# A new order of work in the attention tile, and the first loads packed and reordered

**Profiler page.** The page is one execution under the profiler, slowest core; times in us unless marked ns, Lnnn a source line. Parts: engine busy times, 40 slices in busy tenths (PEclk is TensorE's granted clock), DMA queues, the critical chain, the costliest instruction groups (busy, mean ns, idle before and its releaser), DMA issues.

```text
span 410.3 us, 11913 instructions
## 1 busy us (share of the span) xinstructions
PE 364.7 (89%) x3874; PEld 309.6 (75%) x3874; DVE 282.2 (69%) x921; ACT 211.1 (51%) x546; POOL 227.2 (55%) x262
## 2 busy tenths in 40 slices
PE   7867999999999999999978688697899999998995
PEld 5645867777677776777766576686799999998984
DVE  2535578766786677766788876796656677664695
ACT  2304545676657756577655433332556666664331
POOL 1141677668766787667855374776134444444360
PEclk9979899999999999999999959999989999999999
DMA  7850111022110111011000011234443334321853
GB/s 205 276 162 11 58 57 44 16 57 57 59 25 32 55 55 55 14 41 55 14 2 2 2 66 42 105 110 153 133 148 130 127 131 121 127 94 53 304 198 128
DMA packets 26237, 36.15 MB, mean 88 GB/s; under 512 B 7024, under 2 KB 20080, under 8 KB 26192
## 3 DMA queue, kind: packets, MB, share of 16 engines
q1 hardware_dynamic: 22208, 25.59, 20.8%
q0 software_dynamic: 3408, 9.39, 6.0%
q10 hardware_dynamic: 576, 0.59, 0.5%
HBM read 22.88 MB, written 12.69 MB: 87 GB/s over the span
## 4 chain that ended last, share of the span: by engine, by line
PE 55%; DVE 23%; issue 11%; POOL 3%; DMA 3%; ACT 2%; DVEq 1%; SPq 1%; POOLq 0%
PE ps L809 21%; PE ps L577 7%; DVE smax L1374 4%; PE ps L691 4%; PE ps L678 4%; PE ps L653 3%; PE ps L586 3%; PE ps L624 3%; PE ps L925 2%; PE ps L940 2%; POOL xs_rows L495 2%; PE ps L568 2%; DMA xs<-xs_rows 2%; DVE kv_bd L1325 1%; DVE qf L1312 1%
## 5 line engine op out<-in xcount | busy, mean ns | idle before, releaser
L545 POOL DMA_INDIRECT y_rows<-e_y,out_row x39 | 37.4, 959 | 56.5 <-ACT e_y L1233 56.2
L438 POOL TENSOR_TENSOR st<-mv,eps 128x1 f32<-128x1 f32 x32 | 6.1, 190 | 64.0 <-DVE mv L1288 33.9
L495 POOL DMA_INDIRECT xs_rows<-x_send,pos x32 | 31.2, 974 | 15.5 <-issue 10.1
L472 POOL TENSOR_TENSOR sc<-sc,smax 128x1024 f32<-128x1024 f32 x16 | 31.7, 1983 | 11.3 <-DVE smax L1374 11.3
L465 POOL TENSOR_TENSOR bias_t<-alibi,key_off 128x1024 f32<-128x1024 f32 x16 | 37.8, 2362 | 0.0
L1747 DVE SCALAR_TENSOR_TENSOR e_gg<-e_th,ps 128x176 f32<-128x176 f32 x39 | 13.2, 337 | 26.6 <-ACT e_th L1222 26.5
L577 PE MATMUL ps<-wkv,xn1T 128*128 128x512 f32 x64 | 30.2, 594 | 0.5 <-ACT xn1T L1049 0.5
L809 PE MATMUL ps<-w_hi,s_xh 128*128 128x352 f32 x64 | 22.8, 356 | 7.5 <-DVE s_xl L1644 5.8
L1049 ACT ACTIVATE xn1T<-ps 128x256 f32<-128x256 f32 x16 | 6.2, 384 | 43.1 <-PE ps L568 43.1
L479 POOL TENSOR_TENSOR w_lo<-w_stage,w_hi 128x852 f32 (+1 forms) x14 | 28.0, 1999 | 0.0
L809 PE MATMUL ps<-w_hi,xh 128*128 x78 | 26.9, 345 | 0.9 <-DVE xl L1742 0.6
(11 more groups left out here) (226 smaller groups left out, 1219.0 us busy)
## 6 DMA issues: line engine op xcount, KB each, us to landing
w_stage<-in_w_ffn_dram SPq DMA_DIRECT2D x14, 426.0 KB, 3.4
xs<-xs_rows SPq DMA_DIRECT2D x39, 130.5 KB, 2.1
yg<-y_rows SPq DMA_DIRECT2D x8, 512.0 KB, 7.6
ctxT<-in_ctxT_dram SPq DMA_DIRECT2D x16, 128.0 KB, 2.1
out_dram<-x_all SPq DMA_DIRECT2D x7, 256.0 KB, 2.3
x_all<-in_x_dram SPq DMA_DIRECT2D x1, 1664.0 KB, 9.5
xs_rows<-zeros SPq DMA_DIRECT2D x9, 130.5 KB, 2.0
y_rows<-e_y,out_row POOLq DMA_INDIRECT x39, 2.4
```

The source lines that it names most:

```text
L472: nc.gpsimd.tensor_tensor(v, v, spread(smax[:, :].rearrange("p (h o) -> p h o", o=1), 2, S), ALU.subtract).then_inc(sm["sub_ready"], 1)
L495: nc.gpsimd.indirect_dma_start(out=xs_d[:, :], out_offset=bass.IndirectOffsetOnAxis(ap=pos[:, t, r:r + 1], axis=0), in_=x_send[:, t, :], i ...
L545: nc.gpsimd.indirect_dma_start(out=y_d[:, :], out_offset=bass.IndirectOffsetOnAxis(ap=out_row[:, i:i + 1], axis=0), in_=e_y[:, q, :], in_o ...
```

**Starting point.**

| | before |
|---|---|
| time, median of 3 runs | 415.7 us |
| the three runs | 1885.56, 414.26, 415.7 us |
| the profiled execution: its own time | 412.14 us |
| its span | 410.3 us |
| mean granted TensorE clock, share of full speed | 0.971 |
| PE, TensorE's matmuls, busy | 364.7 us (89%) |
| PEld, its weight loads, busy | 309.6 us (75%) |
| DVE, VectorE, busy | 282.2 us (69%) |
| POOL, GpSimd, busy | 227.2 us (55%) |
| ACT, ScalarE, busy | 211.1 us (51%) |

**Computes.**

```python
x = x + linear_attention(layernorm(x))          # elu(q)+1, elu(k)+1; numerator / denominator; Wo, bo
x = x + cross_attention(layernorm(x), ctx)      # 16 query heads on 4 key heads, alibi, mask, softmax; Wo
x = x + moe(layernorm(x))                       # router, top 2 of 8 experts, and a gated shared expert
```

**Change tried.** Every engine but SyncE gets a new order in its `body`; SyncE's loads are packed into fewer arrays (`heads`, `xw`, `xw_last`, `consts`, laid out by the host) and issued in order of use; x comes in four pieces, each waited for at the tile that is the first to need it. The constants of the routing are waited for by GpSimd in iteration 4, no longer by all engines ahead of iteration 1. GpSimd's `split_low` gets a wait of its own. The diff, cut to its core:

```diff
 # SyncE, the loads
-            sp.dma_start(own_head[:, :], a["own_head"]).then_inc(sm["heads_in"], 16)
-            sp.dma_start(block_mask[:, :], a["block_mask"]).then_inc(sm["heads_in"], 16)
+            sp.dma_start(heads[:, :], a["heads"]).then_inc(sm["heads_in"], 16)
...
-            for s in range(SEQS):
-                src = bass.AP(a["mask"].tensor, a["mask"].offset + s * S, [[0, S], [SEQS * S, TILES], [1, S]])
-                sp.dma_start(mask_u8[s * S:(s + 1) * S, :, :], src).then_inc(sm["mask_in"], 16)
-            sp.dma_start(row_head[:, :], a["row_head"]).then_inc(sm["mask_in"], 16)
-            sp.dma_start(row_half[:, :], a["row_half"]).then_inc(sm["mask_in"], 16)
+            sp.dma_start(mask_u8[:, :, :], a["mask"]).then_inc(sm["mask_in"], 16)
             sp.dma_start(ctxT[:, 0, :, :], ctx_d[:, 0, :, :]).then_inc(sm["ctx_in0"], 16)
-            sp.dma_start(xwk[:, :, :], a["xwk"]).then_inc(sm["w_cross"], 16)
-            sp.dma_start(xwv[:, :, :], a["xwv"]).then_inc(sm["w_cross"], 16)
-            sp.dma_start(xwq[:, :, :], a["xwq"]).then_inc(sm["w_cross"], 16)
-            sp.dma_start(alibi[:, :], a["alibi"]).then_inc(sm["mask_in"], 16)
-            sp.dma_start(x_all[:, 3:TILES, :], x_d[:, 3:TILES, :]).then_inc(sm["x_rest"], 16)
-            sp.dma_start(xwo[:, :, :], a["xwo"]).then_inc(sm["w_cross"], 16)
-            sp.dma_start(w_route[:, :, :], a["w_route"]).then_inc(sm["const_in"], 16)
...
-            sp.dma_start(before[:, :], a["before"]).then_inc(sm["const_in"], 16)
+            sp.dma_start(xw[:, :, :], a["xw"]).then_inc(sm["w_cross"], 16)
+            sp.dma_start(alibi[:, :], a["alibi"]).then_inc(sm["w_cross"], 16)
+            sp.dma_start(x_all[:, 3:6, :], x_d[:, 3:6, :]).then_inc(sm["x_third"], 16)
...
+            next_ctx(1, 1)
+            sp.dma_start(xw_last[:, :, :], a["xw_last"]).then_inc(sm["w_last"], 16)
+            sp.dma_start(x_all[:, 6:TILES, :], x_d[:, 6:TILES, :]).then_inc(sm["x_rest"], 16)
+            sp.dma_start(consts[:, :], a["consts"]).then_inc(sm["const_in"], 16)
 # GpSimd, body
+                if has(t, 2):
+                    rstd1(t + 2)
                 if has(t, -1):
                     score_bias(t - 1)
...
                     rstd2(t)
-                if has(t, 2):
-                    rstd1(t + 2)
                 if splits(t):
+                    pool.wait_ge(sm["ln2_done"], t + 1)
                     split_low(t - FIRST_SPLIT, 1 - q)
 # TensorE, body
                 if has(t, -1):
-                    fill_warm(t, 2)
-                if has(t, -1):
                     project_ctx(t - 1, 1 - q)
-                if has(t, 0):
-                    query_kv(t)
                 if has(t, 1):
                     transpose_x(t + 1)
                 if has(t, -1):
                     project_q2(t - 1)
                 if has(t, 0):
+                    query_kv(t)
+                if has(t, 1):
+                    project_kv(t + 1)
+                if has(t, 0):
                     fill_warm(t, 1)
                     transpose_o(t)
-                if has(t, 1):
-                    project_kv(t + 1)
-                if has(t, -4):
-                    router(t - 4)
...
                     project_q(t + 1)
+                if has(t, -4):
+                    router(t - 4)
                 if has(t, -2):
                     probs_values(t - 2, q)
                 if has(t, -1):
                     scores(t - 1, 0)
-                if has(t, -2):
-                    transpose_o2(t - 2)
-                if has(t, -1):
                     scores(t - 1, 1)
                 if has(t, 1):
                     key_value(t + 1)
+                if has(t, -2):
+                    transpose_o2(t - 2)
 # TensorE, ahead of iteration 1
-                pe.wait_ge(sm["w_cross"], 16 * W_CROSS)
-                pe.wait_ge(sm["const_in"], 16 * W_CONST)
-                pe.wait_ge(sm["consts_v"], 11)
+                pe.wait_ge(sm["w_cross"], 32)
+                pe.wait_ge(sm["consts_v"], CROSS_CONSTS)
 # ScalarE, body
+                if has(t, -1):
+                    k_block(t - 1)
                 if has(t, 1):
                     copy_xn1T(t + 1)
                 if has(t, -1):
-                    k_block(t - 1)
                     v_block(t - 1, 1 - q)
+                    scale_q2(t - 1)
                 if has(t, -2):
                     score_exp(t - 2)
-                if has(t, -1):
-                    scale_q2(t - 1)
                 if has(t, 0):
                     copy_oT(t)
-                if splits(t):
-                    split_high(t - FIRST_SPLIT, 1 - q)
...
                     ln3_norm(t - 3)
+                if splits(t):
+                    split_high(t - FIRST_SPLIT, 1 - q)
                 if has(t, -2):
                     copy_o2T(t - 2)
 # VectorE, body: the order after (routed steps left out)
+                ln1_stats(t + 2), divide(t), (cross_constants() at t = 0),
+                residual2(t - 3), ln3_stats(t - 3), negate_mean3(t - 3), k_v_bias(t + 1), k_feature(t + 1),
+                residual1(t), ln2_stats(t), ln1_norm(t + 2), keep_logits(t - 4), q_feature(t + 1),
+                scale_values(t - 2), ln2_norm(t), score_add(t - 1), score_max(t - 1), block_diagonal(t + 1)
 # VectorE, body: the order before
-                divide(t), residual2(t - 3), ln3_stats(t - 3), k_v_bias(t + 1), k_feature(t + 1),
-                negate_mean3(t - 3), keep_logits(t - 4), residual1(t), ln2_stats(t), scale_values(t - 2), ln2_norm(t),
-                q_feature(t + 1), ln1_stats(t + 2), score_add(t - 1), block_diagonal(t + 1), score_max(t - 1),
-                ln1_norm(t + 2), (cross_constants() at t = 0)
```

More of the change, by code:

```diff
@@ L49 @@
 CHOICE_COLS = sum(CHOICE_PARTS.values())
+HEAD_PARTS = {"bq": KC, "own_head": HALF, "block_mask": P, "row_head": 2, "row_half": 2}
+CONST_PARTS = {"out_rows": TILES, "spare_rows": SLOT_TILES, "rev8": NE, "not_first0": NE * (BATCHES[0][1] + 1),
+               "not_first1": NE * (BATCHES[1][1] + 1), "base": NE, "base_tile": NE, "region_row": NE, "iota_slot": SLOT_TILES, "before": P}
+X_PARTS = {0: "x_first", 1: "x_second", 3: "x_third", 6: "x_rest"}
 W_GU = 0
@@ L83, in splits, with attention_iterations @@
     return not isinstance(t, int) or 0 <= t - FIRST_SPLIT < W_PARTS
-def attention_iterations(eng, body, last, before_0, before_1):
+def attention_iterations(eng, body, last, before):
     for t in range(-1, STEADY.start):
[L91 to L94, removed]
+        if t in before:
+            before[t]()
         body(t, t % 2)
@@ L125, in build, with part @@
         quarter = sb("quarter", [P, 1])
[L126 to L133, removed]
+        consts = sb("consts", [P, sum(CONST_PARTS.values())])
+        def part(packed, parts, name):
+            at = 0
+            for other, width in parts.items():
+                if other == name:
+                    return packed[:, at:at + width]
+                at += width
+        out_rows = part(consts, CONST_PARTS, "out_rows")
+        spare_rows = part(consts, CONST_PARTS, "spare_rows")
+        rev8 = part(consts, CONST_PARTS, "rev8")
+        not_first = [part(consts, CONST_PARTS, f"not_first{b}").rearrange("p (e t) -> p e t", e=NE) for b in range(len(BATCHES))]
+        iota_slot = part(consts, CONST_PARTS, "iota_slot")
+        base = part(consts, CONST_PARTS, "base")
+        base_tile = part(consts, CONST_PARTS, "base_tile")
+        region_row = part(consts, CONST_PARTS, "region_row")
+        before = part(consts, CONST_PARTS, "before")
         ones8 = sb("ones8", [P, NE])
@@ L186, in build @@
             wq = sb_proj("wq", [P, KC, D])
-            bq1 = sb_proj("bq1", [P, KC])
             bkv = sb_proj("bkv", [P, 2 * D])
-            own_head = sb_proj("own_head", [P, HALF])
-            block_mask = sb_proj("block_mask", [P, P])
-            before = sb_proj("before", [P, P])
             mask_u8 = sb_proj("mask_u8", [P, TILES, S], U8)
@@ L222, in build @@
             bo = sb_attn("bo", [P, D])
[L223 to L228, removed]
+            xw = sb_attn("xw", [P, KC, 3 * GROUPS * DH + D])
+            xwk, xwv, xwq = xw[:, :, 0:P], xw[:, :, P:P + GROUPS * DH], xw[:, :, P + GROUPS * DH:]
+            xw_last = sb_attn("xw_last", [P, KC, D + ROUTE])
+            xwo, w_route = xw_last[:, :, 0:D], xw_last[:, :, D:]
+            heads = sb_attn("heads", [P, sum(HEAD_PARTS.values())])
+            bq1 = part(heads, HEAD_PARTS, "bq")
+            own_head = part(heads, HEAD_PARTS, "own_head")
+            block_mask = part(heads, HEAD_PARTS, "block_mask")
+            row_head = part(heads, HEAD_PARTS, "row_head")
+            row_half = part(heads, HEAD_PARTS, "row_half")
             qf = sb_attn("qf", [P, KC, P])
@@ L248, in build @@
             o2T = sb_attn("o2T", [P, KC, P])
-            w_route = sb_attn("w_route", [P, KC, ROUTE])
             xn3T = sb_attn("xn3T", [P, KC, P])
@@ L298, in build @@
```

(147 more changed lines are left out.)

8 lines of the change are left out of this document (2 added, 6 removed).

**Predicted.** The prediction took TensorE to bound the steady attention tile. From 415.7 us it took 6 us for the tiles and 5 us for the start, giving about 404.5 us, 8 times in 10 between 398.5 and 411.

**Outcome.** Run time went down by 2.8%.

| | before | after |
|---|---|---|
| time, median of 10 runs | 414.52 us | 401.38 us |
| ratio, 95% interval | | 0.9717, 0.9673 to 0.976 |
| span of the profiled execution | 410.3 us | 399.4 us |
| PE busy | 364.7 us (89%) | 364.1 us (91%) |
| mean granted TensorE clock | 0.971 | 0.973 |

The first run of the kernel before, 1885.56 us, stands outside the comparison. The ratio is that of the means over the fast runs of each kernel, so it is not quite the quotient of the medians. TensorE is busy for nearly the same time in both traces: of the 10.9 us by which the span is shorter, 10.3 us are time in which it stood still.

What follows compares the result with a forecast made beforehand.

Steps and rivals of the forecast that it cites:

- its sum: Whole kernel: 415.7 us less 6 us for the steady tiles and 5 us for the start, about 404.5 us.
- the waits for the scaled cross output and for the normalised x: Steady attention tile: TensorE's two waits, 0.6 us a tile, all a new order can take out; both expected to go.
- ScalarE's late weight copy: Steady tile: 0.91 us copy, now just ahead of the transposed cross output's copy, gives back some of the tile's gain.
- 0.4 us is left: Steady attention tile: net gain of 0.4 us a tile, over about 15 tiles, 6 us.
- the 3.08 us wait ahead of tile 1: Start: TensorE stood still 3.08 us for VectorE's constants, themselves behind the last of some thirty loads; nothing should be late.
- 5 us for packing and reordering them: Start: loads packed and in order of use leave nothing late, a gain of 5 us.
- some 2 us of slow matmuls behind it: Start, key projection to query projection: TensorE ran slower after the wait, about 2 us in all, counted in the start's gain.
- routing and experts keep their order and only move: Stages after attention: they keep their order and only shift, with no gain or loss counted.
- 11 us were counted: Attention with the start: 6 us from the steady tiles and 5 us from the start.
- 6 us were counted for fifteen: Steady attention tiles: 0.4 us a tile over about 15 tiles, 6 us.

**Why the prediction was right in its sum and wrong in four of its steps.**

**The main cause.** The kernel is 2.8% faster (414.52 to 401.38 us in the medians) because TensorE, which bounds the attention stage, stands still less there and runs fewer matmuls at the lower clock at the start: attention ends 14.27 us earlier (last query projection at 190.23 us, before 204.50). Of that 8.02 us were gained by the fifth tile, at the start, and 6.27 us in the eleven steady tiles after it. Some 3 us are lost again before the end.

**The steady tile: the waits went as foreseen, but they were not all.** The prediction was that the waits for the scaled cross output and for the normalised x are all that a new order can take out, that they go, 0.6 us a tile, that ScalarE's late weight copy gives some back, and that 0.4 us is left. A tile went from 12.98 to 12.41 us, that is 0.57 us, and with the new order alone, on the old loads, it was 12.41 us too: the loads have no part in it. Both waits did go. Two steps failed. First, what is given back is not the weight copy's: the weight load of the cross projection does wait 0.39 us a tile, but with the weight copy put back to mid-tile it still waited 0.33 us, and a tile took 12.35 us. So the copy costs 0.06 us, and the rest is the way from the transpose through ScalarE. Second, the waits were not all that could go: the two halves of the scores, with the transpose of the cross output between them, took 1.66 us before, 0.41 us of it a wait, and the halves in one piece and the transpose behind them take 1.02 us. That is 0.23 us a tile beyond the wait; why the halves are faster in one piece was not tested. A third wait, 0.1 us a tile for the score addition, went too. The three waits (0.7 us) and these 0.23 us, less the 0.3 us by which the cross projection now starts later behind the transposes ahead of it, come near the 0.57 us measured. The order of TensorE and ScalarE does not pay by itself: with VectorE and GpSimd back in their old order under it a tile took 14.79 us and the kernel 434.8 us. The reverse was not run.

**The start: the gain was foreseen, its reason was wrong.** The prediction put the 3.08 us wait ahead of tile 1 down to loads that land late, and counted 5 us for packing and reordering them: the wait and some 2 us of slow matmuls behind it. With the new loads alone the kernel took 415.7 us (0.6% over the kernel before beside it), and the wait was still 2.94 us. VectorE made the constants for which TensorE waited as the last step of its iteration 0 and came to them at 25.18 us, however early the data lay there. In the kernel before, too, VectorE was not waiting for a load there: the last one landed at about 24.8 us and VectorE used it at 24.91 us, when its own list had brought it there. The new order alone left the wait as well, since it then hung on the loads: the last one that the constants need ended a wait of VectorE at 25.67 us. Two conditions ended at about the same time, so that taking away either shows nothing. With the new loads and the constants moved up to VectorE's first division the wait was gone and the third query projection came 6.1 us earlier; 3.1 us of this is the wait, and the other 3 us the slow matmuls behind it, counted as 2 us (the granted clock from 25 to 37 us was 0.73 before and 0.95 with the two together). In the full change the third query projection comes 4.96 us earlier. Another 3.06 us are gained between the third and the fifth, and these are the order's: the new order alone gained 3.07 us there, the loads with the early constants nothing. TensorE's wait for the first score addition fell from 1.74 to 0.72 us, and the slow matmuls behind that one went too (granted clock from 37 to 50 us 0.87 before, 1.00 after).

The Trainium skill, "DMA: Bandwidth & Descriptors", Rules for kernel authors, advises to coalesce many small transfers into one large one. For the loads themselves the trace agrees: with the packed and reordered loads alone the last of the first loads, issued at 9.97 us, took 9.8 us to land, so it was there at about 19.8 us, before at 24.8 us. The kernel's time did not follow (ratio 1.0063), since VectorE, on its old list, came to the constants only at 25.18 us.

**The later stages do not merely shift.** The prediction had routing and experts keep their order and only move. The gain of 14.27 us had shrunk to 11.99 us by the first matmul of the shared expert. With the router moved behind the query projection and the logits kept late, ScalarE's list in the last iteration stands at the router's exponential until 204.04 us, and the copy of the transposed probabilities, whose input was ready at 201.1 us, comes behind it; TensorE waits 3.14 us for it, before 0.40. With the exponential moved behind the copy this wait was 0.3 us. But a new wait of 1.6 us came up at VectorE's scaled values, and the shared expert began only 0.83 us earlier: the late logits hold two lists, not one.

The Trainium skill, "PSUM — Partial Sum Buffer", Engine vs sequencer instructions, states that the queues of ScalarE, VectorE and GpSimd are strictly first in, first out. The trace agrees: ScalarE was idle for 3.40 us ahead of the exponential, though the input of the copy behind it was ready for the last 2.9 us of this.

**The routing stage, and what stays open.** From the shared expert to the end another 1.1 us went (11.99 to 10.9 us in the spans), though GpSimd's last send of rows came 13.3 us earlier (271.08 us, before 284.34). Within the routing stage the traces show a loss by the clock. Two groups of the same products took 6.84 us in the kernel before and 10.62 us after, where the granted clock from 250 to 265 us was 0.73 (before, from 250 to 280 us, 1.00); the gain fell from 12.86 to 9.08 us over them. With the weight copy in mid-tile, which changes nothing in this stage, they took 8.11 us at a clock of 0.94 from 250 to 265 us, and the span was 3.0 us shorter. The kernel before has a slow stretch of its own a little earlier (0.66 from 235 to 250 us), so this is not all the change's doing, and why the clock fell when it did stays open.

**The sum was near by luck.** Attention gained 14.27 us where 11 us were counted: 6.27 us in eleven steady tiles, where 6 us were counted for fifteen, and 8.02 us at the start, where 5 us were. The loss behind attention, 3.4 us in the spans, was not counted. The two nearly cancel, so the spans of the two traces are 10.9 us apart, next to the predicted 11. The medians are 13.1 us apart, as the traced execution of the kernel before (412.14 us) was 2.4 us below its median. Of the 3.1 us by which the predicted 404.5 us lies above the measured median, 1.2 us is the starting point: 415.7 us, the median of three runs, against 414.52 us of ten.

**What to carry to other kernels.**

A wait for a semaphore is named after what came last, and a second condition can lie a fraction of a microsecond behind it. Before a wait is put down to a load, see whether the engine that uses the load was idle ahead of it, and when it would have come to it on its own list; if both end together, both have to move. And when a step is put later on one engine's list, look at every other engine's list for what stands behind it, in the first and last iterations too, where a step that isn't in the loop can be the one that waits.

**What was not expected of the hardware.**

A stop of TensorE of 3.08 us at the start cost about as much again behind it. After that wait in the kernel before, the key projection took 1.06 us in place of 0.61, the granted clock from 25 to 37 us was 0.73, part of it at the lower of the clock's two levels, and the way from the end of the wait to the next query projection took 9.81 us; in the kernel with the new loads and the early constants, where TensorE has the same steps there and no such wait, it took 6.93 us.

The same products of the shared expert took 0.49 us each at the lower level and 0.32 us at the higher one within one trace. In the routing stage this cost one execution 2.5 us against another: two groups of the same products took 10.62 us in the trace after and 8.11 us in that of a kernel with the same steps in this stage, whose span is 3.0 us shorter. The ten runs after lie between 399.64 and 403.69 us; the fastest of them had a mean granted clock of 0.98 and the slowest one of 0.966.
